# DLRM on one core: lookups two to four of the gathered tables are added in the DMA, and the copies of z are dealt out over the counting blocks

**Profiler page.** One profiled execution on the slowest core, in us unless ns is written; L12 is line 12 of the kernel. 1 busy time (PEld: TensorE's weight loads), 2 busy tenths in 40 slices (PEclk: granted clock), 3 DMA queues, 4 the chain that ended last, 5 costly groups with the idle time before them and its releaser, 6 DMA issues.

```text
span 1859.2 us, 34750 instructions
## 1 busy us (share of the span) xinstructions
PE 1437.6 (77%) x13592; PEld 1094.5 (59%) x13592; DVE 1293.8 (70%) x2451; ACT 894.9 (48%) x1708; POOL 1275.6 (69%) x1353
## 2 busy tenths in 40 slices
PE   4666677887978879788797878786968787878855
PEld 1333355765756657566575757575756565756654
DVE  6677777787785867758677676766767677675722
ACT  4455545445454453544545354546453535444423
POOL 7777666577776676767777675767676767776660
PEclk9687788998998989889899889898989898988966
DMA  5776673452333323233232322323434243353210
GB/s 175 263 244 233 208 258 127 174 186 79 129 105 103 127 79 128 90 116 131 79 130 79 129 79 74 129 75 131 145 115 175 90 173 131 132 182 128 77 22 0
DMA packets 69114, 243.17 MB, mean 131 GB/s; under 512 B 26734, under 2 KB 37758, under 8 KB 59597
## 3 DMA queue, kind: packets, MB, share of 16 engines
q1 hardware_dynamic: 25348, 196.10, 28.3%
q0 software_dynamic: 43008, 44.13, 9.8%
q10 hardware_dynamic: 598, 0.73, 0.1%
HBM read 211.95 MB, written 28.91 MB: 130 GB/s over the span
## 4 chain that ended last, share of the span: by engine, by line
PE 59%; DVE 16%; ACT 15%; issue 6%; DMA 4%; SPq 0%; ACTq 0%; DVEq 0%
PE kept_ps L657 31%; ACT z L405 10%; PE count_ps L639 9%; DVE counts L465 7%; PE work_ps L735 6%; PE work_ps L723 4%; DMA raw<-in_kept_rows 3%; ACT counts L350 3%; DVE vec L517 3%; DVE sums L473 2%; PE work_ps L765 2%; PE work_ps L743 2%; DVE raw L479 1%; PE work_ps L667 1%; PE work_ps L709 1%
## 5 line engine op out<-in xcount | busy, mean ns | idle before, releaser
L330 POOL DMA_INDIRECT fetched<-in_emb,row_ids x1344 | 1274.1, 948 | 535.4 <-issue 398.8
L657 PE MATMUL kept_ps<-table,counts 128*128 128x192 bf16 x7840 | 861.6, 267 | 5.7 <-DVE table L484 5.2
L350 ACT ACTIVATE counts<-count_ps 128x784 bf16<-128x784 f32 x640 | 527.4, 824 | 665.0 <-PE count_ps L639 653.7
L465 DVE CAST counts<-count_ps 128x784 bf16<-128x784 f32 x640 | 622.9, 973 | 260.8 <-PE count_ps L639 240.6
L657 PEld LDWEIGHTS kept_ps<-table,counts 128*128 128x128 bf16 x7840 | 692.1, 106 | 151.7 <-issue 140.0
L639 PE MATMUL count_ps<-code_mask,lo_mask 32*128 32x392 bf16 x2560 | 247.7, 366 | 278.9 <-ACT counts L350 160.1
L639 PEld LDWEIGHTS count_ps<-code_mask,lo_mask 32*128 32x128 bf16 x2560 | 77.1, 92 | 407.0 <-issue 373.9
L405 ACT ACTIVATE z<-work_ps 32x56 f32<-32x56 f32 x768 | 197.4, 257 | 114.0 <-PE work_ps L723 105.8
L457 DVE TENSOR_SCALAR code_mask<-ramp,kept_code 128x392 bf16<-128x392 f16 x640 | 217.8, 341 | 0.0
L473 DVE TENSOR_REDUCE sums<-fetched 128x128 f32<-128x512 f32 x168 | 172.3, 1032 | 0.1
L525 DVE COPY z<-work_ps 32x56 f32<-32x56 f32 x256 | 66.6, 260 | 57.1 <-PE work_ps L723 53.0
(11 more groups left out here) (55 smaller groups left out, 556.9 us busy)
## 6 DMA issues: line engine op xcount, KB each, us to landing
table<-split_rows SPq DMA_DIRECT2D x60, 2352.0 KB
split_rows<-table SPq DMA_DIRECT2D x12, 2352.0 KB
fetched<-in_emb,row_ids POOLq DMA_INDIRECT x1344
raw<-in_kept_rows SPq DMA_DIRECT2D x84, 224.0 KB, 2.8
tw0z_sb<-in_tw0z SPq DMA_DIRECT2D x1, 1792.0 KB
row_ids<-in_sparse_idx SPq DMA_DIRECT2D x1, 660.0 KB, 9.1
bw_sb<-in_bw ACTq DMA_DIRECT2D x1, 512.0 KB
tw_sb<-in_tw SPq DMA_DIRECT2D x1, 512.0 KB
```

The source lines that it names most:

```text
L330: pool.indirect_dma_start(out=fetched[:, n % FETCH_RING, t, l, :], out_offset=None, in_=emb_rows, in_offset=bass.IndirectOffsetOnAxis(ap=r ...
L350: act.activation(counts_to(v, 0), counts_from(0), ACT.Copy).then_inc(low_copied, 1)
L465: dve.tensor_copy(counts_to(v, 1), counts_from(1)).then_inc(high_copied, 1)
L657: last = pe.matmul(kept_out(at), counts[:, i % 2, c, :], table[:, k % 2, c, :], start=(at % 2 == 0 and h == 0 and c == 0), stop=(h == 1 an ...
```

**Starting point.**

| | us |
|---|---|
| median of 3 executions | 1864.69 (1860.68 to 1871.21) |
| the profiled execution | 1861.01 |
| its span | 1859.2 |
| TensorE busy (matmuls) | 1437.6 (77%) |
| VectorE busy | 1293.8 (70%) |
| GpSimd busy | 1275.6 (69%) |
| ScalarE busy | 894.9 (48%) |
| mean granted TensorE clock | 0.881 of full speed |

**Reference program.**

```python
for W, b in bot:                                  # 13 -> 512 -> 256 -> 64
    x = relu(x @ W.T + b)
E = vmap(lambda tab, ix: tab[ix].sum(axis=1), in_axes=(0, 1), out_axes=1)(emb_tables, sparse_idx)
Tcat = concatenate([x[:, None, :], E], axis=1)    # 27 vectors a sample
Z = einsum('bim,bjm->bij', Tcat, Tcat)
li, lj = np.tril_indices(27, k=-1)
R = concatenate([x, Z[:, li, lj]], axis=1)
h = R                                             # 415 -> 512 -> 256 -> 1
for i, (W, b) in enumerate(top):
    h = h @ W.T + b
    h = sigmoid(h) if i == len(top) - 1 else relu(h)
```

**Modification.** GpSimd's gathers write straight into `sums`. The first lookup of a table is a plain gather, the second to fourth add to what lies there (`compute_op` add). They are issued lookup by lookup over four batches of the group's pairs, and each batch waits until its previous lookup has landed. `fetched`, the semaphore `summed` and VectorE's sums are gone, and `sums` has four slots instead of three. TensorE's transposes wait for the batches. Within a turn, the copies of z are dealt out over the units of that stage, some behind each unit's own work. The four gram stages get a double share of the units. In the last group, ScalarE and VectorE each copy two samples of a turn.

```diff
--- before.py
+++ after.py
@@ -20,14 +20,14 @@
 SPANS = ((1, 6), (2, 4), (3, 4), (3, 6), (3, 4), (2, 6), (2, 6))
 MASK_RING = 8
 AHEAD = 5
-FETCH_RING = 8
-SUMS_RING = 3
+SUMS_RING = 4
+BATCHES = ((0, 3), (3, 6), (6, 8), (8, 13))
 PIECES = 3
 PART = 7
 RAW_RING = 4
-STAGES = 12
+SHARES = (1, 1, 2, 2, 2, 2, 1, 1, 1, 1, 1, 1)
+STAGES = len(SHARES)
 ACT_SAMPLES, DVE_SAMPLES = (0, 1, 2), (3,)
-US_HEAD, US_PAIR, US_SPLIT, US_STEP, US_DENSE, US_MARGIN = 6.0, 10.1, 15.0, 6.6, 30.0, 14.0
 
 
 def dlrm_kernel(nc, dense, sparse_idx, kept_idx, emb, kept_rows, bw0, bb0, bw1, bb1, bw2, bb2, tw0x, tw0z, tb0, tw1, tb1,
@@ -93,8 +93,16 @@
         for j in range(blocks):
             block_at[m, h, blocks * (g - spans[uses[m][0]][0]) + j] = blocks * i + j
 
-    fetches = [(g, k) for g in range(groups) for k in range((tables - kept_of[span_of[g]]) // 2)]
-    fetch_end = [sum(1 for f in fetches if f[0] <= g) for g in range(groups)]
+    batches, landed = [], {}
+    issued = [0] * len(BATCHES)
+    for g in range(groups):
+        pairs = (tables - kept_of[span_of[g]]) // 2
+        for l in range(lookups):
+            for n, (first, end) in enumerate(BATCHES):
+                members = range(2 * first, 2 * min(end, pairs))
+                batches.append((g, l, n, members, issued[n]))
+                issued[n] += len(members)
+                landed[g, n] = issued[n]
 
     span_units = [blocks * 2 * kept * size for size, kept in SPANS] + [0]
     units_before = [span_units[0]]
@@ -102,8 +110,8 @@
         s = span_of[g]
         done, size = g - spans[s][0], len(spans[s])
         for stage in range(STAGES):
-            part = done * STAGES + stage + 1
-            units_before.append(sum(span_units[:s + 1]) + span_units[s + 1] * part // (size * STAGES))
+            part = done * sum(SHARES) + sum(SHARES[:stage + 1])
+            units_before.append(sum(span_units[:s + 1]) + span_units[s + 1] * part // (size * sum(SHARES)))
     assert units_before[-1] == units and HALF % PART == 0
     first_halves = 2 * MOST_KEPT
     parts = HALF // PART
@@ -111,15 +119,14 @@
     def units_after_stage(g, stage):
         return units_before[g * STAGES + stage + 1]
 
-    landed_at_stage = []
-    at = US_HEAD + 2 * US_PAIR + US_SPLIT * first_halves
-    for g in range(groups):
-        at = max(at, US_HEAD + US_PAIR * fetch_end[g])
-        for stage in range(STAGES):
-            landed = int((at - US_HEAD - US_MARGIN) / US_PAIR)
-            landed_at_stage.append(min(max(landed, fetch_end[g]), len(fetches)))
-            at += US_DENSE / STAGES
-            at += US_STEP / blocks * (units_before[g * STAGES + stage + 1] - units_before[g * STAGES + stage])
+    def z_shares(g, turn, samples, other):
+        if g == groups - 1:
+            samples = samples[:2] + other[:max(0, 2 - len(samples))]
+        copies = [(r, q) for r in samples for q in range(4)]
+        begin, end = units_before[g * STAGES + 2 + turn], units_after_stage(g, 2 + turn)
+        parts = max(1, end - begin)
+        for n in range(parts):
+            yield range(begin + n, min(begin + n + 1, end)), copies[len(copies) * n // parts:len(copies) * (n + 1) // parts]
 
     emb_rows = emb.rearrange("t r d -> (t r) d")
     idx_by_lane = sparse_idx.rearrange("(g p) t l -> p g (t l)", p=P)
@@ -137,7 +144,6 @@
         row_ids = sb("row_ids", [P, groups, per_group], I32)
         base_int = sb("base_int", [P, most_fetched, lookups], I32)
         table_base = sb("table_base", [P, per_group])
-        fetched = sb("fetched", [P, FETCH_RING, 2, lookups, dim])
         sums = sb("sums", [P, SUMS_RING, most_fetched // 2, 2, dim])
         identity = sb("identity", [P, P])
         identity_16 = sb("identity_16", [P, P], BF16)
@@ -197,8 +203,7 @@
         identity_made = sem("identity_made")
         consts_set = sem("consts_set")
         ids_ready = sem("ids_ready")
-        gathered = [sem(f"gathered{k}") for k in range(FETCH_RING)]
-        summed = sem("summed")
+        gathered = [sem(f"gathered{n}") for n in range(len(BATCHES))]
         raw_in = [sem(f"raw_in{n}") for n in range(RAW_RING)]
         high_made = sem("high_made")
         high_placed = sem("high_placed")
@@ -319,18 +324,21 @@
                                pattern=[[-1, P]], channel_multiplier=1).then_inc(identity_made, 1)
 
             pool.wait_ge(ids_ready, 1)
-            for n, (g, k) in enumerate(fetches):
-                if n == fetch_end[0]:
-                    pool.wait_ge(ids_ready, 2)
-                if n >= FETCH_RING:
-                    pool.wait_ge(summed, n - FETCH_RING + 1)
-                for t in range(2):
-                    for l in range(lookups):
-                        column = (2 * k + t) * lookups + l
-                        pool.indirect_dma_start(
-                            out=fetched[:, n % FETCH_RING, t, l, :], out_offset=None, in_=emb_rows,
-                            in_offset=bass.IndirectOffsetOnAxis(ap=row_ids[:, g, column:column + 1], axis=0),
-                        ).then_inc(gathered[n % FETCH_RING], 16)
+            for g, l, n, members, before in batches:
+                if l == 0 and n == 0:
+                    if g == 1:
+                        pool.wait_ge(ids_ready, 2)
+                    if g >= SUMS_RING:
+                        pool.wait_ge(turned, 2 * (g - SUMS_RING) + 2)
+                if before > 0:
+                    pool.wait_ge(gathered[n], 16 * before)
+                for t in members:
+                    column = t * lookups + l
+                    pool.indirect_dma_start(
+                        out=sums[:, g % SUMS_RING, t // 2, t % 2, :], out_offset=None, in_=emb_rows,
+                        in_offset=bass.IndirectOffsetOnAxis(ap=row_ids[:, g, column:column + 1], axis=0),
+                        compute_op=ALU.bypass if l == 0 else ALU.add,
+                    ).then_inc(gathered[n], 16)
 
         @block.scalar
         def _(act):
@@ -399,9 +407,11 @@
                 last.then_inc(placed_low, 1)
 
             def copy_z(g, turn):
-                act.wait_ge(z_done, turns * g + turn + 1)
-                for r in ACT_SAMPLES:
-                    for q in range(4):
+                for n, (unit_range, copies) in enumerate(z_shares(g, turn, ACT_SAMPLES, DVE_SAMPLES)):
+                    kept_units(unit_range.start, unit_range.stop)
+                    if n == 0:
+                        act.wait_ge(z_done, turns * g + turn + 1)
+                    for r, q in copies:
                         last = act.activation(z_to(turn, r, q), z_from(r, q), ACT.Copy)
                 last.then_inc(z_copied_act, 1)
 
@@ -430,7 +440,6 @@
                 after_stage(g, 1)
                 for turn in range(turns):
                     copy_z(g, turn)
-                    after_stage(g, 2 + turn)
                 after_stage(g, 6)
                 after_stage(g, 7)
                 finish(g)
@@ -464,16 +473,6 @@
                     dve.wait_ge(multiplied, i - 1)
                 dve.tensor_copy(counts_to(v, 1), counts_from(1)).then_inc(high_copied, 1)
 
-            def sum_lookups(begin, end):
-                for n in range(begin, end):
-                    g, k = fetches[n]
-                    if g >= SUMS_RING and k == 0:
-                        dve.wait_ge(turned, 2 * (g - SUMS_RING) + 2)
-                    dve.wait_ge(gathered[n % FETCH_RING], 16 * 2 * lookups * (n // FETCH_RING + 1))
-                    dve.tensor_reduce(sums[:, g % SUMS_RING, k, :, :],
-                                      fetched[:, n % FETCH_RING, :, :, :].rearrange("p t l d -> p t d l"),
-                                      AX.X, ALU.add).then_inc(summed, 1)
-
             def make_rest(b):
                 dve.wait_ge(high_placed, b + 1)
                 dve.tensor_tensor(raw[:, b % RAW_RING, :, :], raw[:, b % RAW_RING, :, :], beside(b, 0),
@@ -519,9 +518,11 @@
                 last.then_inc(placed_high, 1)
 
             def copy_z(g, turn):
-                dve.wait_ge(z_done, turns * g + turn + 1)
-                for r in DVE_SAMPLES:
-                    for q in range(4):
+                for n, (unit_range, copies) in enumerate(z_shares(g, turn, DVE_SAMPLES, ACT_SAMPLES[::-1])):
+                    kept_units(unit_range.start, unit_range.stop)
+                    if n == 0:
+                        dve.wait_ge(z_done, turns * g + turn + 1)
+                    for r, q in copies:
                         last = dve.tensor_copy(z_to(turn, r, q), z_from(r, q))
                 last.then_inc(z_copied_dve, 1)
 
@@ -591,15 +592,11 @@
             for v in range(blocks):
                 copy_counts(v)
             make_masks(blocks + AHEAD - 1, blocks + AHEAD)
-            summed_to = 0
             for unit in range(units_before[0]):
                 k, r = divmod(unit, blocks)
                 kept_units(unit, unit + 1)
                 if k + 1 < first_halves:
```

(14 more changed lines are left out.)

**Effect.** The kernel now needs 25.3% more time.

The changed kernel took 2336.8 us (median of 4, 2335.7 to 2337.4) against 1865.0 us before: a ratio of 1.253, interval 1.249 to 1.256. It is 25% slower.

The account below looks back on a forecast made before the run. Two chains were taken to run side by side, with GpSimd's gathers setting the end and TensorE keeping up: last gather at 1675 us, landing 5, tail 35, making 1716; plus 14 allowance and 4 span-to-median gave 1734 us, range 1705 to 1810.

Parts of the forecast that it names:

- the first one: GpSimd's 1344 gathers, 0.95 us each plus 0.30 us of issue: about 1,675 us of work, so last gather at 1675 us.
- The forecast's rival: On GpSimd: 0.3 us more on each of 1008 adding gathers gives about 2,030 us; chance of slower 0.18.
- all 135.4 us of waits for sums: GpSimd's waits for VectorE's sums to free a buffer, claimed to vanish with the 168 sums of 1.03 us.
- Waits for the earlier lookup of a batch: New GpSimd waits before adding gathers, claimed to cost 0 to 20 us, with 17.5 us of other gathers between.
- uneven stages: Allowance in the sum, together with batch waits: about 14 us.
- From the last gather's start to the second transposes: Landing at the kernel's end: about 5 us instead of 8.6 us, because no sum follows.
- The tail behind these: Work after the second transposes: 39.8 us before, less 4 x 1.1 us, so 35 us.
- the 4.4 us forecast: Saving in the last turns, 4 x 1.1 us, as ScalarE copies two samples instead of three.
- Dealing out the copies: Takes most of TensorE's 160 us of waits for ScalarE; with VectorE's relief, TensorE gains about 150 us.

**Why the prediction was wrong.**

The main cause: an indirect gather that adds holds GpSimd for 1.55 us where a plain one holds it for 0.94 us. There are 1008 of them, about 610 us more on an engine that already had 1,675 us of work in a kernel of 1,865 us. Taking only the add flag away brought the time from 2336.8 to 1725.9 us.

**The step that failed** is the first one: that GpSimd had "about 1,675 us of work" before and after, so that its last gather would start at 1675 us. The forecast carried 0.95 us and 0.30 us from the plain gathers over to all 1344 gathers of the changed kernel. Measured were 1.55 us for each adding one, and the last gather started at 2295.2 us. No row of the kernel before had an adding gather in it, so the term had no measurement under it, and it was multiplied by 1008. In the sum the add itself stood at nothing; it cost 0.61 us each time.

**The way to the other side was named, but priced too low.** The forecast's rival was an adding gather that costs 0.3 us more, about 2,030 us in all. The forecast of 1734 us with the measured 610 us on top gives 2344 us, against 2336.8 us measured. The chance of 0.18 for slower and the upper end of 1810 us were too confident for a term that no row bore on.

**The rest of the sum held in total, in part because errors cancelled.** With plain gathers in the same order, and so with the lookups not added, the kernel took 1725.9 us; the forecast was 1734 us, made of these parts:
- The last gather was forecast to start at 1675 us. It started at 1684.1 us. The gathers were busy no longer than before (1272.2 us against 1274.1 us), but the idle time put down to issue grew from 398.8 us in 1308 gaps to 409.1 us in 1342. The forecast took off all 135.4 us of waits for sums, and each of these 35 gaps still needs its 0.30 us of issue once the wait is gone.
- Waits for the earlier lookup of a batch were given up to 20 us, and with uneven stages 14 us in the sum. GpSimd has no such wait in its list: all idle time of note ahead of gathers is issue. That this allowance covered the 9 us of the point above is luck.
- From the last gather's start to the second transposes, about 5 us were forecast and 2.5 us measured. The tail behind these was forecast at 35 us and took 37.1 us: the four turns saved 3.9 us, near the 4.4 us forecast, but the 56 matmuls of `z` took 8.86 us instead of 7.49 us. So the whole, 39.6 us against 40 us, hides two misses.
- Dealing out the copies was to free about 150 us of TensorE's time. Put into the kernel before by itself, with the double share for the gram stages, it brought TensorE's waits for ScalarE's counts from 160.1 to 3.8 us, and the time from 1867 to 1750 us (ratio 0.938, interval 0.935 to 0.940). TensorE's idle time fell by only 46 us, as other waits grew; its busy time fell by 64 us, at a mean granted clock of 0.917 instead of 0.881 of full speed. The forecast had no term for the clock, and no run parts its share from that of the waits.

**What the sums on VectorE were really worth.** The forecast took away with the 168 sums GpSimd's 135 us of waits. In the kernel before with only the copies dealt out, all sums still on VectorE, these waits were 23 us and the time 1750.3 us. The changed kernel with plain gathers, which has no sums, took 1725.9 us. So beside the dealing, taking away the sums was worth about another 24 us, and the adding gathers cost 611 us for it. What the sums' removal would be worth without the dealing wasn't run, so how much of the 135 us belongs to which half isn't shown.

**Why the dealing didn't show.** With adding gathers, the kernel without the dealt copies took 2341.1 us and with them 2336.8 us. TensorE sat up to 83 us at a time before a group's transposes, so what it saved in the counting blocks it only waited longer for. Of the 4.3 us, 3 us show in the two profiles' spans, nearly all in the last group, where ScalarE copies two samples a turn instead of three.

What the extra 0.61 us consists of is only bounded. It doesn't move with the bytes (half of them: 1.55 us still), and little with the rows (0.52 us at 64 lanes, 0.60 us at 128). The Trainium skill, Perfetto Trace Analysis, "DMA Instruction — SWDGE (GPSIMD)", says that the profiled end of such an instruction is the moment when the descriptors are written, not when the data has moved. The traces fit this: with half the bytes the instruction is as long, and the transposes start 1.6 us after an adding gather's end and 1.6 us after a plain one's too. A queue still full of the adding gathers' packets is unlikely as the reason: the first plain gather right behind a row of adding ones takes 1.00 us. Whether the fixed part is a longer program on GpSimd or the writing of another list wasn't tried. The Trainium skill, DMA: Bandwidth & Descriptors, "SWDGE vs HWDGE vs iDMA", has accumulation as possible only from GpSimd, so no other engine's queue was there to move it to; no run here tried one.

**What to carry to other kernels.**

An add in the DMA isn't free to the engine that issues it: count the instructions that change their kind, and measure one of the new kind before its price is multiplied by a thousand. If the issuing engine is near the bound (here 1,675 us of work in 1,865 us), work moved there makes the kernel slower as soon as it exceeds what is left, whatever it frees elsewhere. And when two changes come together, ask of a wait which of them ends it: here the cheap one, spreading a burst of copies with more counting work around them, was worth 6% by itself and by itself removed most of the wait that the costly one was to remove. Look at busy time beside the waits, too: over half of that gain came as shorter matmuls at a higher granted clock, and less than half out of idle time.

**What the runs showed of the hardware.**

- An indirect gather of 128 rows of 256 B takes 0.944 us of GpSimd and 32 packets when plain, and 1.549 us and 144 packets when it adds into SBUF; with rows of 128 B the adding one stays at 1.549 us.
- For the same matmuls TensorE was busy 1437.6 us in the kernel before, at a mean granted clock of 0.881, and 1373.3 us with the copies dealt out, at 0.917; the 7840 matmuls of counts by rows took 267 and 255 ns on average.
- At 64 lanes the plain gather takes 0.90 us and the adding one 1.42 us: half the rows save 5% and 8%. Fewer, fuller gathers are cheaper than many narrow ones in both kinds.
- The queue's packets are 336 x 32 + 1008 x 144 = 155,904 in the changed kernel. In the kernel with two lookups of 64 lanes they are 96,768, or 288 for each table of a group; less 32 and 144 for the two full gathers this leaves 112 for the two half ones, which would fit 32 for the plain and 80 (one a row, and 16) for the adding one; the trace doesn't separate them. The DMA engines' share of time for this queue rose from 9.8% to 18.4% of a longer span, and stayed off the path.
